# Sums of M in another order on VectorE, and the loads of the v weights placed earlier in the last row block

### What is the reference?

```python
def layer(x, adj, W, Wq, Wk):            # x: 128 x 64 x 1024, adj: 128 x 64 x 64
    output = einsum('bni,io->bno', x, W)
    q, k = einsum('bni,io->bno', x, Wq), einsum('bni,io->bno', x, Wk)
    alpha = einsum('bno,bmo->bnm', q, k)
    alpha = maximum(alpha, 0.0) * (adj != 0)
    alpha = softmax(alpha, axis=1)
    return layernorm(x + einsum('bnm,bmo->bno', alpha, output))
```

### Which lines change?

The quarters of M lie at other addresses. GpSimd makes one sum of M instead of three; VectorE makes the other two, and the sum of m_a21 and m_a22 is made once, in the place where P5 keeps it, instead of twice. The order of the splits on ScalarE and VectorE changes: P2's comes before the difference m_a11, P4's high part before P6's, P6's and P4's low parts later. The first block of y1 is added before P6's data is split (first row block). In the last row block the four loads of w_v are issued before the softmax weights of block 6 are stored.

```diff
-        m_a12 = place("m_a12", [P, HALF, H], f32, 176 * KIB)
-        m_a21 = place("m_a21", [P, HALF, H], f32, 184 * KIB)
-        m_a22 = place("m_a22", [P, HALF, H], f32, 192 * KIB)
-        m_a11 = place("m_a11", [P, HALF, H], f32, 200 * KIB)
+        m_a21 = place("m_a21", [P, HALF, H], f32, 176 * KIB)
+        m_a22 = place("m_a22", [P, HALF, H], f32, 184 * KIB)
+        m_a11 = place("m_a11", [P, HALF, H], f32, 192 * KIB)
+        m_a12 = place("m_a12", [P, HALF, H], f32, 200 * KIB)
...
+        MC_HI_AT = {P1: 1, P7: 2, P2: 3, P4: 4, P6: 5, P5: 6, P3: 7}
...
@@ SyncE
                     sp.wait_ge(scored, 3 * s)
                     land(s, B12)
+                    if s == SGS - 1:
+                        sp.wait_ge(prod_done, products(s, P1, 3))
+                        load_wv(mc_raw[0][:, 1, :, :], 0, 0)
+                        load_wv(mc_raw[0][:, 0, :, :], 0, 1)
+                        sp.wait_ge(prod_done, products(s, P2, 3))
+                        load_wv(mc_raw[1][:, 1, :, :], 1, 0)
+                        load_wv(mc_raw[1][:, 0, :, :], 1, 1)
                     store_attn(s - 1)
...
             s = SGS - 1
-            sp.wait_ge(prod_done, products(s, P1, 3))
-            load_wv(mc_raw[0][:, 1, :, :], 0, 0)
-            load_wv(mc_raw[0][:, 0, :, :], 0, 1)
-            sp.wait_ge(prod_done, products(s, P2, 3))
-            load_wv(mc_raw[1][:, 1, :, :], 1, 0)
-            load_wv(mc_raw[1][:, 0, :, :], 1, 1)
@@ ScalarE
             block_hi(0, P2, B21)
+            split_hi(P4, m_a22[:, :, :]).then_inc(mc_hi, 1)
             act.wait_ge(m_s2, 1)
             split_hi(P6, m_a11[:, :, :]).then_inc(mc_hi, 1)
-            split_hi(P4, m_a22[:, :, :]).then_inc(mc_hi, 1)
...
-                else:
-                    act.wait_ge(m_s4, 1)
-                    act.wait_ge(mc_lo, MC_AT[P2])
...
@@ VectorE
-            add(mc_raw[P6][:, 1, :, :], m_a21[:, :, :], m_a22[:, :, :]).then_inc(m_s1t, 1)
-            dve.wait_ge(m_s1t, 1)
-            dve.wait_ge(mc_lo, 2)
-            sub(m_a11[:, :, :], mc_raw[P6][:, 1, :, :], m_a11[:, :, :]).then_inc(m_s2, 1)
+            add(mc_raw[P5][:, 1, :, :], m_a21[:, :, :], m_a22[:, :, :]).then_inc(m_s1, 1)
             m_lo(P2, m_a12[:, :, :])
             block_lo(0, P2, B21)
+            dve.wait_ge(m_s1, 1)
+            dve.wait_ge(mc_lo, MC_AT[P7])
+            sub(m_a11[:, :, :], mc_raw[P5][:, 1, :, :], m_a11[:, :, :]).then_inc(m_s2, 1)
             dve.wait_ge(m_s2, 1)
-            m_lo(P6, m_a11[:, :, :])
-            m_lo(P4, m_a22[:, :, :])
+            sub(mc_raw[P3][:, 1, :, :], m_a12[:, :, :], m_a11[:, :, :]).then_inc(m_s4, 1)
...
-                for t in range(TILES):
-                    operand_lo(s, P6, t, t2_raw[:, t, :])
-                for o in range(4):
+
+                def first_block(o):
                     dve.wait_ge(prod_done, products(s, P2, o))
                     dve.wait_ge(p1_copied, 4 * s + o + 1)
                     add(y1[:, o, :], psum[:, 4 + o % 3, :], y1[:, o, :]).then_inc(c11_ready, 1)
+
+                if s == 0:
+                    first_block(0)
+                    m_lo(P6, m_a11[:, :, :])
+                for t in range(TILES):
+                    operand_lo(s, P6, t, t2_raw[:, t, :])
+                for o in range(0 if s > 0 else 1, 4):
+                    first_block(o)
+                if s == 0:
+                    m_lo(P4, m_a22[:, :, :])
                 sum_lo(s, P7)
@@ GpSimd
             sub(mc_raw[P7][:, 1, :, :], m_a11[:, :, :], m_a21[:, :, :]).then_inc(m_s3, 1)
-            pool.wait_ge(m_s2, 1)
-            sub(mc_raw[P3][:, 1, :, :], m_a12[:, :, :], m_a11[:, :, :]).then_inc(m_s4, 1)
-            add(mc_raw[P5][:, 1, :, :], m_a21[:, :, :], m_a22[:, :, :]).then_inc(m_s1, 1)
```

More of the change, by code:

```diff
@@ L119, in graph_attention_resnorm @@
         mc_hi, mc_lo = sem("mc_hi"), sem("mc_lo")
-        m_s3, m_s1t, m_s2, m_s4, m_s1 = sem("m_s3"), sem("m_s1t"), sem("m_s2"), sem("m_s4"), sem("m_s1")
+        m_s3, m_s2, m_s4, m_s1 = sem("m_s3"), sem("m_s2"), sem("m_s4"), sem("m_s1")
         x_landed = [[sem(f"x_landed{b}_{t}") for t in range(TILES)] for b in range(4)]
@@ L541, in _ @@
                 if s == 0:
-                    act.wait_ge(m_s1, 1)
                     split_hi(P5, mc_raw[P5][:, 1, :, :]).then_inc(mc_hi, 1)
@@ L669, in m_lo @@
             def m_lo(k, raw):
-                dve.wait_ge(mc_hi, MC_AT[k])
+                dve.wait_ge(mc_hi, MC_HI_AT[k])
                 split_lo(k, raw).then_inc(mc_lo, 1)
@@ L742, in _ @@
                     if s == 0:
-                        dve.wait_ge(mc_lo, MC_AT[P6])
+                        dve.wait_ge(mc_lo, MC_AT[P2])
                         dve.wait_ge(m_s4, 1)
```

### What did one profiled run look like?

One profiled execution on the slowest core, in us unless ns is written; L12 is line 12 of the kernel. 1 busy time (PEld: TensorE's weight loads), 2 busy tenths in 40 slices (PEclk: granted clock), 3 DMA queues, 4 the chain that ended last, 5 costly groups with the idle time before them and its releaser, 6 DMA issues.

```text
span 1530.2 us, 20328 instructions
## 1 busy us (share of the span) xinstructions
PE 1497.9 (98%) x8064; PEld 1192.2 (78%) x8064; DVE 853.3 (56%) x1258; ACT 540.3 (35%) x839; POOL 412.4 (27%) x300
## 2 busy tenths in 40 slices
PE   8979999999999999999899999999999999999997
PEld 7867888888888888888777777777777777777775
DVE  5247354545454453544687665665665665656564
ACT  5233233232323223232434334333333333433432
POOL 0133112130403031130652333233233233233320
PEclk9999999999999999999999999999999999999999
DMA  7010210212120211112422443443344344344332
GB/s 281 0 55 1 79 46 28 84 42 84 42 84 15 83 42 61 57 35 83 154 83 93 154 155 127 141 155 141 126 156 152 125 158 155 112 155 155 123 116 98
DMA packets 75806, 154.42 MB, mean 101 GB/s; under 512 B 17344, under 2 KB 19392, under 8 KB 75712
## 3 DMA queue, kind: packets, MB, share of 16 engines
q1 hardware_dynamic: 75712, 153.13, 29.0%
HBM read 117.44 MB, written 35.65 MB: 100 GB/s over the span
## 4 chain that ended last, share of the span: by engine, by line
PE 93%; DVE 4%; DMA 1%; issue 0%; ACT 0%; POOL 0%; SPq 0%; DVEq 0%
PE psum L311 28%; PE psum L313 27%; PE psum L312 27%; PE psum L367 7%; PE psum L355 4%; DVE op L654 1%; DVE mc L654 1%; DMA mc_raw<-w_v 1%; DVE mc_raw L657 0%; POOL mc_raw L879 0%; DVE wv_s L660 0%; DVE y L657 0%; DMA w_land<-wk_t 0%; DVE vop L654 0%; DVE t_raw L660 0%
## 5 line engine op out<-in xcount | busy, mean ns | idle before, releaser
L311 PE MATMUL psum<-op,mc 128*128 128x512 f32 x896 | 353.6, 395 | 15.4 <-DVE op L654 13.0
L311 PE MATMUL psum<-mc,vop 128*128 128x512 f32 x896 | 365.2, 408 | 0.0
L312 PE MATMUL psum<-op,mc 128*128 128x512 f32 x896 | 350.8, 392 | 0.0
L313 PE MATMUL psum<-op,mc 128*128 128x512 f32 x896 | 350.6, 391 | 0.0
L312 PE MATMUL psum<-mc,vop 128*128 128x512 f32 x896 | 348.9, 389 | 0.0
L313 PE MATMUL psum<-mc,vop 128*128 128x512 f32 x896 | 348.9, 389 | 0.0
L311 PEld LDWEIGHTS psum<-mc,vop 128*128 128x128 f32 x896 | 168.2, 188 | 61.4 <-ACT u L474 21.0
L882 POOL TENSOR_TENSOR op_raw<-xr 128x512 f32<-128x512 f32 x64 | 96.0, 1534 | 442.0 <-PE psum L313 442.0
L311 PEld LDWEIGHTS psum<-op,mc 128*128 128x128 f32 x896 | 169.5, 189 | 52.8 <-DVE op L654 13.9
L312 PEld LDWEIGHTS psum<-mc,vop 128*128 128x128 f32 x896 | 168.3, 188 | 40.2 <-issue 7.4
L313 PEld LDWEIGHTS psum<-op,mc 128*128 128x128 f32 x896 | 169.4, 189 | 35.5
(11 more groups left out here) (75 smaller groups left out, 1580.7 us busy)
## 6 DMA issues: line engine op xcount, KB each, us to landing
xr<-x_t SPq DMA_DIRECT2D x128, 256.0 KB, 4.2
xp<-x_t SPq DMA_DIRECT2D x128, 256.0 KB, 3.3
rows<-x SPq DMA_DIRECT2D x64, 512.0 KB, 4.6
out<-rows SPq DMA_DIRECT2D x64, 512.0 KB, 2.6
w_land<-wq_t SPq DMA_DIRECT2D x16, 256.0 KB, 8.0
w_land<-wk_t SPq DMA_DIRECT2D x16, 256.0 KB, 6.1
mc_raw<-w_v SPq DMA_DIRECT2D x4, 1024.0 KB, 9.7
adj_int<-adj_t SPq DMA_DIRECT2D x16, 128.0 KB, 2.1
```

What stands on the lines that cost most here:

```text
L311: nc.tensor.matmul(dst, left[0], right[0], start=first, stop=False, skip_group_check=chain)
L312: nc.tensor.matmul(dst, left[0], right[1], start=False, stop=False, skip_group_check=chain)
L313: return nc.tensor.matmul(dst, left[1], right[0], start=False, stop=last, skip_group_check=chain)
```

### What were the times without the change?

| what | us |
|---|---|
| time, median of 3 (lowest, highest) | 1529.99 (1529.34, 1530.78) |
| the profiled execution: its time, its span | 1531.97, 1530.2 |
| TensorE busy | 1497.9 (98%) |
| VectorE, ScalarE, GpSimd busy | 853.3, 540.3, 412.4 |
| TensorE waits for low parts of data (L654) | 13.0 in 2 waits, longest 7.8 |
| TensorE waits for y (L657) | 2.4 before a product, 1.8 before the scores of B12 |
| GpSimd: sum of M for P3, from 100.93 | 6.57 |
| GpSimd: sum of M for P5, from 107.46 | 4.95 |
| the first two w_v loads are issued at, landed (chain) | 736.15, 751.57 |

### Did it help?

New time over old: 0.9916, so faster.

The changed kernel takes 1516.95 us (median of 4 runs, 1515.66 to 1518.25) against 1529.66 for the kernel before beside it: ratio 0.9916, 95% interval 0.9898 to 0.9933, or 12.7 us less. The profiled execution took 1518.25 us, with a span of 1516.5. (The execution that the trace of the kernel before shows took 1531.97 us, also above its median, so the spans differ by 13.7 us and not by 12.7.)

A forecast was written before the change was run, and what follows sets the result against it. TensorE was taken to bound the kernel (1497.9 of 1530.2 us busy), so only waits and the slow clock behind them could be won. Gains of 12 and 7 us: 1530 less 19, 1511 us, range 1507 to 1518.

The forecast's parts named there:

- two sums off GpSimd, P2's split first: P6 at about 119, gain 12 us: Set-up of M, block 0: P2 ready at 103.3, before P1 ends; P6 starts at 119, not 131.0; gain 12 us.
- the loads come in time, gain 7 us: Last row block: w_v loads asked for when P1 and P2 end, not at 736, are there in time; gain 7 us.
- The low parts end near 756, before P4 ends at 759: Last row block: P5's low parts, ending at 764.4 before, end near 756, before P4 ends at 759.
- The wait for C12 grows from 1.8 to some 2 or 3: Last row block: C12's last sums move up about 6 to 8 us; TensorE's wait there grows from 1.8 to 2 or 3.
- Ends slower: the longer VectorE list meets GpSimd's sums of P7, 1534 us: Before P6: splits take double; P6, P7 and P4 wait in turn, clock low: 1534 us; chance of slower 0.02.

The follow-up runs named there:

- the set-up part alone: The changed kernel with the four w_v loads put back in their old place, against the kernel before: 1520.13 us, ratio 0.9929, 10.3 us less.

### Why was the prediction right, and where it was not?

**The main cause.** The change makes the kernel 12.7 us faster, and most of that in the set-up: counted from the first sum of M, product P6 of the first row block starts 12.9 us sooner (at 118.2 and not 130.9). TensorE's waits before P2 (7.8 us) and before P2's last quarter (2.4 us) are gone against one of 0.6, which is 9.5 us; the other 3.4 us are matmuls of P2 that ran at a low granted clock (0.88 and 0.63 in two windows) and now run at 1.00. Some of that 3.4 comes and goes: in the kernel with only the loads moved, whose set-up is the old one, the second wait was 1.3 us, the clock behind it 1.00, and P6 came 1.6 us sooner than in the trace of the kernel before. With the set-up part alone the kernel was 10.3 us faster, with the moved loads alone 2.45; together that is the whole.

The time, 1516.95 us, is near the upper end of the stated range (1507 to 1518), and 6 us above the forecast of 1511: the mechanism of both steps was there, the size of the second was not.

**Step "two sums off GpSimd, P2's split first: P6 at about 119, gain 12 us": right, and for a reason that is wider than the one given.** The prediction named the collision: the four low parts of P2's data, block B21 of x, took 11.19 us on VectorE while GpSimd made two sums. The changed kernel shows 2.49. The list of durations was right to half a microsecond (P6's data ready forecast for 118.4, measured 118.2, with the first sum 0.3 later). But freeing B21 is not enough. With nothing changed but GpSimd's sums begun after B21, B21 took 2.50 us and P2 did not wait, yet the kernel took 1532.1 us against 1530.4: the first sum, now beside VectorE's splits, took 8.72 us, T2 (P6's data, a sum of x blocks) and the copies of y1 (the output of P1 and P2) stood behind it, and P2's last quarter waited 12.0 us for the first block of y1. The collision had moved, and the sums still stood in front of T2. In the changed kernel three things are gone together: the collision, the length of the sums in front of T2 (2.3 us each on VectorE), and the first block's place behind T2's low parts, to which the prediction gave no gain of its own. Taken back one at a time, the early first block costs 4.9 us and the place of P3's sum 1.9, each counted against the kernel before beside it; in the traces P6 starts 5.3 and 2.4 us later. If these two add up, some 5 us of P6's 12.9 are left. How they divide between P2's split standing first, the sum for P5, made once on VectorE, and the new addresses wasn't tried. (The addresses do something by themselves: before, y1 lay where m_a12 lay, so that ScalarE's copies of y1 waited for P3's sum, which reads it. With P3's sum given back to GpSimd in the changed kernel, from 104.72 to 109.35, the copies started at 106.50.)

**Step "the loads come in time, gain 7 us": the mis-sized term, 2.45 us measured.** The loads did come in time, and VectorE's idle 6.8 us are gone. Three parts of the sum were off:

- "The low parts end near 756, before P4 ends at 759": they end at 748.18 in the changed kernel, which is 760.7 in the time of the kernel before, 1.6 us too late for P5. The chain begins with GpSimd's sums for P5, which can't start before P7 ends; they took 6.79 us. The last low part then took 4.86 us where its kind takes 1.1 to 1.6. GpSimd's sum of w_v for P7 ran beside it (742.58 to 747.63), and transfers of x landed then too. The low part ended 0.55 us after that sum, and so it did in the kernel with only the loads moved (757.73 and 758.28), which speaks for the sum; no run was made to tell the two apart.
- "The wait for C12 grows from 1.8 to some 2 or 3": it grew to 3.9. The chain behind the low parts kept its length, 32.8 us to the last sums of C12 in both traces (764.4 to 797.2, 748.2 to 781.0), so it moved up by 3.7 us and not by the forecast 6 to 8.
- The clock behind that wait wasn't in the sum. The granted clock is 0.54 from 781.1 to 787; the scores took 3.68 us instead of about 2.0 and the first four matmuls 2.0 instead of 1.1, some 2.5 us. That is as much as the low clock behind P5's old wait of 5.3 us had cost (38 matmuls in 10.9 us where 48 fit, about 2.3 us).

With the two last sums of C12 put in front of one split on VectorE, the wait of 3.9 us shrank to 0.20, the clock stayed at 1.00 and the kernel took 1512.26 us, which is 5.5 us more gain than the change's own 12.7 (18.2, each against the kernel before beside it). So most of the missing gain lay in the order of VectorE's queue there and not in the work itself.

**"Ends slower: the longer VectorE list meets GpSimd's sums of P7, 1534 us": a small part of it happened.** The split of P4 took 2.85 instead of 2.29 us and GpSimd's four sums 7.90 instead of 5.92; P7 didn't wait.

The sum of 19 us was 6.3 too high, 4.6 of it in the second term (7 against 2.45) and 1.7 in the first (12 against 10.3: with the set-up part alone a low clock in the last block, behind a wait of 2.5 us, took some 1.6 us back).

### What carries over to other kernels?

When two engines slow each other, follow what stands behind the slow work on both before giving the fix a gain: here GpSimd's sums put later only moved the collision and the wait, and taking them off GpSimd, with the short add that TensorE waited for put first, brought its next product forward by 12.9 us. In an in-order queue, put the short operation that a product waits for ahead of the long splits: two adds of 0.6 us each moved up were worth 5.5 us here. When a wait of the bounding engine is to shrink or grow, price the clock behind it as well; here waits of 2.5 to 5.3 us cost 1.6 to 2.6 us on top of themselves, and those of 7.8 and 2.4 us in the set-up 3.4 together.

### What did the runs show of the hardware?

The same 128x2048 sum (M's, for P3) took GpSimd 4.63 us with VectorE idle beside it, 6.57 in the kernel before and 8.72 where VectorE split weights meanwhile; VectorE's split of the same size took 2.29 alone and 4.0 (two in 8.02) beside GpSimd. Sums of y, which read one operand from PSUM, took 0.6 us each beside GpSimd (three in 1.88, changed kernel, from 118.08) as without it (three in 1.87, kernel before, from 125.71). The page "SBUF — State Buffer" of the Trainium skill, section "Who interferes with whom", says that a VectorE instruction with two SBUF inputs contends with a GpSimd one that reads SBUF, and that one with at most one SBUF input does not, outside the modes that use both port pairs; the traces agree with both.

Of TensorE's clock: behind waits of 7.8, 5.3, 3.9, 3.4, 2.5 and 2.4 us it ran partly at its lower level, 1.2 GHz of 2.4 (windows at 0.88, 0.78, 0.54, 0.72, 0.68 and 0.63; matmuls every 0.43 us instead of 0.23), behind waits of 1.8, 1.6, 1.3 and 1.1 us the windows show 1.00. The two shortest of the first group have a longer wait ahead of them in their runs: the 2.5 us follow one of 5.1 us by 33 us, the 2.4 us one of 7.8 us by 12 us. The same instructions don't always meet the same clock: with the old set-up, 126.4 to 131.0 us shows 0.63 in the trace of the kernel before and 1.00 in that of the kernel with only the loads moved.
